# Wider expert slots in the first layer, later key-stack loads, and re-placed small steps in a two-layer cross-attention and expert kernel

### What does this kernel compute?

```python
x = x + L0_xattn(LN(x), ctx, ctx)   # one head, masked softmax over 375 keys, then @ W.T + b
x = x + L0_ffn(LN(x))               # 8 experts, each token to the best one, times its probability
x = x + L1_xattn(LN(x), ctx)        # 16 heads of depth 16: q, k, v projections, softmax, @ Wo.T + bo
x = x + L1_ffn(LN(x))               # 8 experts, two per token, at most 140 tokens per expert

# an expert of the first layer (256 -> 1024 -> 256); tokens are never dropped here
h = gelu(t @ w1[e] + b1[e]); y = h @ w2[e] + b2[e]
out = where(routes == e, y, out) * route_prob_max

# an expert of the second layer
C = int(1.25 * S / E)               # 140; a token whose rank within the expert is over C is dropped
h = relu(xin @ w1[e] + b1[e]); out = (h @ w2[e] + b2[e]) * weight
```

### Which lines change?

- Slots of the first layer hold 168 tokens in place of 140; those of the second layer stay at 140. Both sizes are carried through buffers, transposes, matmuls and scatters.
- The key stacks of batches 0 and 1 are loaded after the last slot's weights (and after the overflow branch), where they stood between the weights of slots 2 to 5.
- The first query pair is projected ahead of keys(2, 0), and is split, saved and loaded in two halves of 8 heads.
- In layer 1's routing, GpSimd does the sum of the hot columns, the token's number and weight, the row and the running count, which VectorE did.
- The dummy matmuls are put between the first heads (three instead of none behind heads 8 to 11), ahead of the first maxima, and between all steps of the last batch's tail; GpSimd's last wait is dropped.

The core of the diff (k is the layer, c an index of half the channels):

```diff
-    CAP = int(1.25 * B * T / NE)
-    HC = CAP // 2
+    CAPS = (int(1.5 * B * T / NE), int(1.25 * B * T / NE))
+    HALF = [n // 2 for n in CAPS]
+    WIDE, HIGH = max(CAPS), max(HALF)
     N_OVER = 6
-    STRIDE = 8 * CAP
+    STRIDE = 8 * CAPS[0]
...
-    HOPS, HOPS2 = 7, 9
+    HOPS, HOPS2 = 7, 7
...
-    SPLITS = [("k", 0), ("k", 1), ("q", 0), ("k", 2), ("q", 1), ("k", 3), ("q", 2), ("k", 4), ("k", 5), ("q", 3), ("k", 6), ("k", 7)]
-    LATE = 6
+    SPLITS = [("k", 0), ("k", 1), ("h", 0), ("h", 1), ("k", 2), ("q", 1), ("k", 3), ("q", 2), ("k", 4), ("k", 5), ("q", 3), ("k", 6), ("k", 7)]
+    LATE = 7
...
+        yT = [ctx[0][:].rearrange("p k d -> p (k d)")[:, 0:DC * n].rearrange("p (c t) -> p c t", c=DC) for n in CAPS]
+        hT = [qsplit[:].rearrange("p u r c t -> p (u r c t)").bitcast(f32)[:, 0:FC * n].rearrange("p (f t) -> p f t", f=FC)
+              for n in CAPS]
...
+        def query_bank(p, o):
+
+            if p == 0:
+                return bank[(5, 7)[o]][:, 0:2 * T]
+            return bank[Q_BANK[p]][:, o * 2 * T:(o + 1) * 2 * T]
...
             def store_queries(p):
-                sp.wait_ge(S["part_l"], nth_split("q", p))
-                sp.dma_start(q_parts[p].rearrange("i c u p t -> p (i c u) t"),
-                             qparts[p % 2].rearrange("p i c (u t) -> p (i c u) t", u=2)).then_inc(S[f"q_saved{p % 2}"], 16)
+                for o in range(DC):
+                    sp.wait_ge(S["part_l"], nth_split("q", p) if p else nth_split("h", o))
+                    saved = S["q_half"] if p == o == 0 else S[f"q_saved{p % 2}"]
+                    sp.dma_start(q_parts[p, o].rearrange("i u p t -> p (i u) t"),
+                                 qparts[p % 2][:, o].rearrange("p i (u t) -> p (i u) t", u=2)).then_inc(saved, 16)
...
             for s in range(2, NE):
-                u, b, g = s % 2, (s - 2) // DC, s % DC
+                u = s % 2
                 sp.wait_ge(F[0]["x_free"], s - 1)
                 load_tokens(0, s, u)
                 sp.wait_ge(F[0]["up"], 4 * (s - 1))
                 load_first(0, s, u)
                 sp.wait_ge(F[0]["down"], s - 1)
                 load_second(0, s, u)
-                if b < 2:
-                    sp.wait_ge(S[f"k_saved{b}"], 16)
-                    load_key_stack(b, g)
...
             overflow(0)
+            for b in range(2):
+                sp.wait_ge(S[f"k_saved{b}"], 16)
+                for g in range(DC):
+                    load_key_stack(b, g)
             for u in range(2):
                 sp.wait_ge(F[0][f"added{u}"], 32 * (NE // 2))
             for n, (a, b) in enumerate(((0, 2), (2, B))):
                 sp.dma_start(gone[:, a:b], acc[0][a * T:b * T, :].rearrange("(b t) d -> t b d", t=T)).then_inc(S[f"x2_in{n}"], 16)
             store_queries(0)
+            sp.wait_ge(S["q_half"], 16)
+            load_query_stack(0, 0)
             sp.wait_ge(S["q_saved0"], 16)
-            for b in range(2):
-                for g in range(DC):
-                    load_query_stack(b, g)
+            load_query_stack(0, 1)
+            for g in range(DC):
+                load_query_stack(1, g)
...
+            def place_hot(b):
+
+                pool.wait_ge(R[1]["step"], b * HOPS2 + 4)
+                pool.tensor_tensor(hot16[:], hot[:, 0], hot[:, 1], ALU.add).then_inc(R[1]["hot"], 1)
+                pool.tensor_scalar(topf[:], topi[:, 0:2], float(CAPS[1]), None, ALU.mult).then_inc(R[1]["place"], 1)
+
+            def place_weight(b, u):
+                for c in range(2):
+                    pool.tensor_copy(xrow[c][u][:, D:D + 1], tokid[:, b:b + 1])
+                pool.wait_ge(R[1]["step"], b * HOPS2 + 5)
+                for c in range(2):
+                    pool.tensor_tensor(xrow[c][u][:, D + 1:D + 2], wexp[:, c:c + 1], rb[:, 0:1], ALU.mult)
+
+            def place_row(b, u):
+
+                pool.wait_ge(R[1]["step"], b * HOPS2 + 7)
+                pool.wait_ge(R[1]["place"], 4 * b + 1)
+                pool.tensor_tensor(ra[:], topf[:], rs[:], ALU.add)
+                pool.tensor_scalar(keep[:], rs[:], float(CAPS[1]), FAR, ALU.is_ge, ALU.mult).then_inc(R[1]["place"], 1)
+                pool.wait_ge(R[1]["place"], 4 * b + 2)
+                pool.tensor_tensor(ra[:], ra[:], keep[:], ALU.add).then_inc(R[1]["place"], 1)
+                pool.wait_ge(R[1]["place"], 4 * b + 3)
+                pool.wait_ge(R[1]["row2"], b + 1)
+                pool.tensor_copy(pos[u][:], ra[:]).then_inc(R[1]["row"], 1)
+
+            def place_seen(b):
+                pool.tensor_tensor(seen[:], seen[:], hot16[:], ALU.add).then_inc(R[1]["place"], 1)
+                pool.wait_ge(R[1]["place"], 4 * b + 4)
+                pool.tensor_copy(seen16[:], seen[:]).then_inc(R[1]["seen"], 1)
...
                 if late:
                     rsqrt(3, b - 1)
+                if late:
+                    place_hot(b - 1)
                 if early:
                     max_parts(b + 1, 0)
                 if late:
+                    place_weight(b - 1, 1 - u)
+                    place_row(b - 1, 1 - u)
                     scatter(b - 1, 1 - u)
+                    place_seen(b - 1)
             rsqrt(3, B - 1)
+            place_hot(B - 1)
+            place_weight(B - 1, 1)
+            place_row(B - 1, 1)
...
-                added(s % 2, s // 2)
+                if s + 1 < NE:
+                    added(s % 2, s // 2)
...
             queries_turn(0)
+            queries(0)
             keys(2, 0)
-            queries(0)
             keys(2, 1)
             queries_turn(1)
             queries(1)
+            pe.wait_ge(S["part_r"], nth_part("h", 1))
             for c in range(DC):
                 last = mm(bank[7][0:T, 0:D], bvT[:, c, :], wT[:, WO, c, :], start=(c == 0), stop=(c == 1))
             last.then_inc(S["bo_ps"], 1)
...
-                if 1 < h < HPC:
-                    keep_clock(1, 5)
+                if h > 1:
+                    keep_clock(1 if h < HPC else 3, 5)
             pe.wait_ge(S["bo_sb"], 1)
             pe.wait_ge(S["consts_made"], 5)
             pe.wait_ge(S["strips_clear"], 1)
-            pe.wait_ge(S["part_r"], nth_part("q", 0))
+            keep_clock(2, 5)
             maxes_turn(0, 0)
...
-            for i in sorted(before_steps):
-                before_steps[i](B - 1, 1)
-                if i == 5:
-                    pe.wait_ge(S["x3"], B)
-                    keep_clock(5)
-                if i == 10:
-                    keep_clock(5)
-            keep_clock(34)
+            keep_clock(2)
+            out_tokens(B - 1, 1)
+            pe.wait_ge(S["h_rinv"], B)
+            keep_clock(1, 5)
+            out_turn(B - 1, 1)
+            keep_clock(2, 5)
+            out_project(B - 1, 1)
+            keep_clock(12, 5)
+            choice_turn(B - 1, 1)
+            keep_clock(2, 5)
+            choice_logits(B - 1, 1)
+            keep_clock(10, 5)
+            choice_ranks(B - 1, 1)
+            keep_clock(34, 5)
...
+            def queries_half(o):
+
+                act.wait_ge(S["q_ps"], o + 1)
+                query_high(0, o).then_inc(S["part_h"], 1)
...
             queries_copy(0)
-            queries_high(0)
-            middle("q", 0)
+            for o in range(DC):
+                queries_half(o)
+                middle("h", o)
+            queries_copy(1)
             keys_high(2)
-            queries_copy(1)
             middle("k", 2)
...
-            rest("q", 0)
+            for o in range(DC):
+                rest("h", o)
+                low("h", o)
             queries_add(2)
-            low("q", 0)
             rest("k", 2)
...
                 hopped(b, 2)
+                if not (isinstance(b, int) and b == 0):
+                    dve.wait_ge(R[1]["seen"], b)
...
-                            12: (lambda b, u, it: choose_hot(b), lambda b, u, it: choose_sum(b)),
-                            14: (lambda b, u, it: place_number(b, u), lambda b, u, it: place_weight(b, u)),
-                            15: (lambda b, u, it: place_ranks(b), lambda b, u, it: place_sum(b)),
-                            16: (lambda b, u, it: place_row(b), lambda b, u, it: place_done(b, u)),
-                            17: (lambda b, u, it: place_seen(b),)}
+                            12: (lambda b, u, it: choose_hot(b),),
+                            14: (lambda b, u, it: choose_share(b),),
+                            15: (lambda b, u, it: place_ranks(b), lambda b, u, it: place_sum(b))}
```

More of the change, by code:

```diff
@@ L91, in build_program @@
         neg_half = sb("neg_half", [T, 1])
[L92 to L93 removed]
+        pad_i = sb("pad_i", [HIGH, 2], i32)
+        empty = sb("empty_rows", [HIGH, 2, RW])
         wT = sb("weights_T", [P, 5, DC, D])
@@ L191, in build_program @@
         S = {n: sem(n) for n in (
-            "passed", "consts_made", "consts_step", "chain", "empty_made", "hide_made",
+            "passed", "consts_made", "consts_step", "chain", "made",
```

(66 more changed lines are left out.)

108 lines of the change are left out of this document (44 added, 64 removed).

### What does the profiler show before the change?

The page is one execution under the profiler, slowest core; times in us unless marked ns, Lnnn a source line. Parts: engine busy times, 40 slices in busy tenths (PEclk is TensorE's granted clock), DMA queues, the critical chain, the costliest instruction groups (busy, mean ns, idle before and its releaser), DMA issues.

```text
span 447.0 us, 9318 instructions
## 1 busy us (share of the span) xinstructions
PE 398.0 (89%) x3435; PEld 336.3 (75%) x3435; DVE 193.9 (43%) x678; ACT 180.5 (40%) x502; POOL 124.6 (28%) x222
## 2 busy tenths in 40 slices
PE   7999889999878998788999999999998789999980
PEld 3767567899878997663877777678776469999970
DVE  4356355421211111277778685777784311112110
ACT  1433235424331423152565565555565104344230
POOL 3544333013210311232421331313321211423422
PEclk9999699999998999899899999999999699999995
DMA  8999002589999850215995687678600015898711
GB/s 254 371 409 356 22 21 59 137 264 299 302 303 320 283 200 4 87 31 145 349 211 132 157 207 164 161 208 206 154 12 15 13 40 202 269 282 302 213 18 13
DMA packets 35117, 80.41 MB, mean 180 GB/s; under 512 B 11106, under 2 KB 22805, under 8 KB 30338
## 3 DMA queue, kind: packets, MB, share of 16 engines
q1 hardware_dynamic: 30882, 74.50, 54.7%
q0 software_dynamic: 4032, 4.97, 4.6%
q10 hardware_dynamic: 160, 0.37, 0.4%
HBM read 66.06 MB, written 15.04 MB: 181 GB/s over the span
## 4 chain that ended last, share of the span: by engine, by line
PE 68%; DVE 12%; DMA 9%; issue 3%; ACT 2%; POOL 2%; SPq 1%; ACTq 0%; DVEq 0%; POOLq 0%
PE bank L861 14%; PE bank L851 12%; DMA xtok<-slot_tokens 7%; PE bank L710 5%; DVE head_max L1729 5%; PE bank L727 4%; PE bank L991 4%; PE bank L962 4%; PE bank L976 3%; PE bank L979 3%; PE bank L654 2%; PE bank L1009 2%; PE bank L751 2%; DMA slot_tokens<-xpair,pos 2%; PE bank L933 2%
## 5 line engine op out<-in xcount | busy, mean ns | idle before, releaser
L851 PE MATMUL bank<-queries_rest,w 128*128 128x140 f32 x576 | 74.1, 283 | 1.3 <-DVE queries_rest L1533 1.3
L861 PE MATMUL bank<-query_split,w 128*128 128x140 f32 x576 | 74.0, 288 | 0.0
L1729 DVE TENSOR_REDUCE head_max<-bank 112x1 f32<-112x375 f32 x128 | 67.1, 540 | 12.9 <-PE bank L962 12.3
L851 PEld LDWEIGHTS bank<-queries_rest,w 128*128 128x128 f32 x576 | 70.8, 190 | 1.6 <-issue 1.6
L861 PEld LDWEIGHTS bank<-query_split,w 128*128 128x128 f32 x576 | 71.5, 194 | 0.0
L1296 ACT ACTIVATE probsT<-bank 125x336 f32<-125x336 f32 x128 | 56.5, 450 | 36.9 <-PE bank L979 35.5
L1219 ACT ACTIVATE query_split<-bank,small 128x140 f32<-128x140 f32 x144 | 46.5, 373 | 45.0 <-PE bank L851 45.0
L1545 DVE TENSOR_SCALAR xpair<-bank,slot_meta 70x256 f32<-70x256 f32 x36 | 15.7, 475 | 83.6 <-PE bank L869 83.6
L962 PE MATMUL bank<-key_stack,query_stack 128*112 128x375 bf16 x128 | 44.0, 348 | 6.5 <-DVE head_max L1729 5.9
L979 PEld LDWEIGHTS bank<-query_stack,key_stack 128*125 128x125 bf16 x384 | 43.0, 139 | 3.0
L979 PE MATMUL bank<-query_stack,key_stack 128*125 128x112 bf16 x384 | 42.5, 221 | 0.0
(11 more groups left out here) (197 smaller groups left out, 567.8 us busy)
## 6 DMA issues: line engine op xcount, KB each, us to landing
w<-in_L_up SPq DMA_DIRECT2D x18, 1024.0 KB, 6.6
w<-in_L_down SPq DMA_DIRECT2D x18, 1024.0 KB, 6.4
key_stack<-key_parts SPq DMA_DIRECT2D x32, 281.2 KB, 4.9
key_parts<-key_split SPq DMA_DIRECT2D x8, 562.5 KB
ctx<-in_ctx_rows SPq DMA_DIRECT2D x8, 384.0 KB, 10.7
key_stack<-key_parts SPq DMA_DIRECT2D x16, 187.5 KB, 4.9
query_stack<-query_parts SPq DMA_DIRECT2D x32, 84.0 KB, 4.1
xtok<-slot_tokens SPq DMA_DIRECT2D x18, 142.2 KB
```

What stands on the lines that cost most here:

```text
L851: last = mm(bank[1 + q][:, r * CAP:(r + 1) * CAP], w1[u][:, c, f * P:(f + 1) * P], xsT[u][:, c, :], start=(c == 0), stop=(c == 1))
L861: last = mm(bank[5][:, d * CAP:(d + 1) * CAP], w2[u][:, f, d * P:(d + 1) * P], hT[:, f, :], start=(f == 0), stop=(f == FC - 1))
L1729: v.tensor_reduce(hmax[g][:, j:j + 1], bank[score_bank(b * NH + h)][0:T, 0:KL], axis=AX.X, op=ALU.max).then_inc(S["h_max"], 1)
```

### How fast was the old version?

| | |
|---|---|
| time, median of 3 | 445.48 us (443.32 to 447.02) |
| the profiled execution | 448.64 us |
| its span | 447.0 us |
| mean granted TensorE clock | 0.956 of full speed |
| TensorE busy | 398.0 us (89%) |
| VectorE / ScalarE / GpSimd busy | 193.9 / 180.5 / 124.6 us |
| first layer's expert slots | 83.9 to 181.5 us |
| second layer's expert slots | 366.9 to 434.8 us |

### What did the forecast say?

TensorE was taken to bound the kernel; 14 us from layer 0's slots + 1.5 from queries + 1 from routing - 0.8 for GpSimd's chain, about 16 us, gave 429.5 us, between 425 and 435.

### Did it help?

Run time went down by 4.2%.

| | before | changed |
|---|---|---|
| first comparison: median of 4 | 445.87 us (443.32 to 447.02) | 431.44 us (425.26 to 434.50) |
| second comparison, other runs: median | 444.36 us (7 runs) | 425.89 us (4 runs, 425.66 to 431.14) |
| ratio to before (95% interval) | | 0.9583 (0.9487 to 0.9679), then 0.9622 (0.954 to 0.9705) |
| profiled executions, span | 447.0 us | 432.3 us and 423.9 us |

The changed kernel is 14.4 us faster by the medians of the first comparison and 18.5 us by those of the second. Two of the four changed runs of the first comparison, 434.24 and 434.50 us, are in a slower state; the median takes them in, and the ratio goes by the other two.

What follows compares the result with a forecast made beforehand.

Steps and rivals of the forecast that it cites:

- The largest term: Layer 0's expert slots: eight wide slots of 10.0 us, no overflow, take 80 us against 93.9; removes 14 us, transfer waits included.
- the smaller terms: Outside layer 0's slots, estimates: first heads 1.5 us forward, lighter VectorE routing 1 us, GpSimd's chain costing 0.8 us, dummies about even.
- two readings: Layer 0's slots: overflow held roughly 25 and 15 tokens at most, under the 28 gained; products scale with columns, 10.0 us per slot.
- The transfer waits: Layer 0's slots: waits behind key stacks end because these 3 MB load while slots 6 and 7 compute; included in 14 us.
- VectorE's lighter routing: Layer 1's head loop: gives 1 us where heads wait for maxima.
- GpSimd's longer chain: Tail ahead of layer 1's experts: more dependent steps on GpSimd cost 0.8 us once.
- Halved query split: Ahead of layer 1's first heads: with the earlier projection, brings the first heads 1.5 us forward.
- Dummies: Behind heads 8 to 11 and in the tail: dummy matmuls cost about as much as the clock gives back.

### Why was the prediction right, and where its parts were not?

Forecast were 429.5 us (425 to 435); measured were 431.44 and, in the second comparison, 425.89 us. The largest term was right; that the total came so near is in part luck, since the smaller terms were off both ways and the stage ahead of the experts moves by more than they do.

**The main cause.** The wider slots, 168 tokens in place of 140, are worth about 14 us. They do away with the two overflow slots of layer 0 and with TensorE's waits for transfers. With slots of 140 put back, and all else of the change kept except that the key stacks stand between the weights as before, the kernel took 439.57 us; with slots of 168 and the key stacks in the same place it took 425.41 us. In the trace the stretch of the first layer's experts falls from 93.2 to 79.5 us. The kernel before took 93.9 us there. The forecast of this term was 14 us; 14.4 us came. It rested on two readings that both held. GpSimd's queue had moved only 0.02 and 0.01 MB in the windows of the overflow slots' scatters, so neither expert could be more than about 25 tokens over 140, and none reached 168; the scatters fell from 20 to 16. And products scale with columns: a fed slot went from 8.37 to 9.89 us (forecast 10.0). The traces split the 13.7 us between these two kernels so: two overflow slots of 9.1 us are gone and eight slots are 1.52 us longer, which leaves 6.0 us; 5.4 us of waits for tokens are gone; and the products behind the longest wait, 5.53 us at a lower clock, took 1.7 us more than the others' 3.86. About 0.6 us is left over. So less than half of the gain is the overflow slots' work, once the wider slots are paid for.

**The transfer waits.** Before the change, loads of layer 1's keys (the key stacks) stood in SyncE's queue between the expert weights, and TensorE waited for what stood behind them. The forecast put the end of these waits down to the key stacks loading later, during slots 6 and 7. They do load there, but that step was wrong, though the sum hid it. With wide slots and the key stacks back between the weights, no wait came back (79.5 us, 425.41 us). With narrow slots and late key stacks, the waits did not go away: the regular slots ran free at 8.37 us each, but the first overflow slot's weights stood behind twelve key-stack transfers and landed 13.8 us after they were issued; the stretch took 97.2 us and the kernel 444.44 us, as long as before the change. What hides the transfers is the longer slot: 1.5 us more of products in each for nearly the same 2 MB of weights.

**VectorE's lighter routing: mis-sized.** Moving routing steps from VectorE to GpSimd was forecast to give 1 us in the loop over layer 1's heads; it gives 3.6 us. With the routing steps back on VectorE the loop took 132.2 us against 128.6, and the kernel 430.02 against 425.89 us. TensorE's waits for head maxima in the profile before summed to 5.9 us; they fell to 2.0 us. The loop fell by 4.6 us in all; the other 1.0 us has no run of its own, and the trace before has a spell at the lower clock (granted 0.50 from 213 to 216 us) where the loop begins. VectorE was only 43% busy over the span, but in the loop it was what the scores waited for. The cost of GpSimd's longer chain was forecast at 0.8 us in the tail. It was 0.6 us there, and 1.7 us more that the forecast left out: the first tokens of layer 1's experts came later, TensorE idled 1.7 to 1.9 us for them in place of 1.1, and the first products then ran in part at the lower clock (5.72 us for the first 32 where they take 4.05 at the full one).

**Halved query split: nothing seen.** Projecting the first pair's queries earlier and splitting them in halves was forecast to bring the first heads 1.5 us forward. The stretch from the last expert results to the first head scores took 27.7 us before and 27.3 to 28.1 us after. The queries are saved 1.3 us earlier (18.2 us behind the turn of the last results in place of 19.5), but in both kernels TensorE also waits, ahead of the first heads, for the split of the second pair of batches, which was not brought forward; in the changed kernel it idles 1.38 us for it. The chain of the changed kernel, faster execution, shows as what ends last a step of the third pair's norm, which VectorE works ahead of that split, and then the split:

```profile
183.46 1.39 POOL ln_rstd L512
...
186.17 0.73 DVE queries_rest L1531 x2
```

No run took the halves alone, so their own effect is read from the traces only.

**Dummies.** Forecast was that they cost about what the clock gives back. By the whole time it holds: with the dummy matmuls put back where they were, the kernel took 425.30 us against 425.89, no difference that the runs can tell. By the stretches, those among the first heads cost 1.2 us (8.7 us in place of 7.5, both at the full clock), and those in the tail bring 1.8 us (19.5 in place of 21.3). The experts behind it are 1.7 us shorter without them (67.3 in place of 69.0), but that is the clock behind the wait for the first tokens, told above: with the dummies kept and GpSimd's chain short, the experts took 67.3 us as well.

**Not foreseen.** The end, from the turn of the last results, fell from 12.8 to 10.4 us in the changed kernel. All variants have GpSimd's last wait dropped and lie at 10.4 to 10.9 us. No run put it back, so that this wait is the cause is likely but not shown.

**The range.** Ahead of the experts, the changed kernel took 81.0 us in one execution and 87.5 us in another, with TensorE's granted clock at 0.50 from 50 to 56 us and from 64 to 70 us in the slower one. That alone spans 6.5 us, more than any small term, and goes far to explain why the first median was above the forecast and the second below it. The kernel before took 83.9 us there, with one such spell (0.69 from 52 to 58 us). So 2.9 us of the difference to the faster execution are clock in a stage that the forecast counted as unchanged; whether the kernel before meets such spells more often, or by chance, no run shows. The stretches behind that stage sum to 18 to 20 us less than before, not 16.

### What carries over to other kernels?

Before pricing a change of a capacity, read from the queue's bytes how full the rare slots are: here that decided whether two slots of 9 us vanish or stay. A stage in which products wait for transfers isn't helped by moving a transfer to its end while something else still queues there; here it was helped by more compute per byte of weights. And an engine's share of the whole span says little: price small steps on it by the waits that it ends within the stage. Ask also what waits at the end of a chain that is made longer: here 0.6 us more of waiting brought a lower clock that cost 1.7 us.

### What did the runs show of the hardware?

- A float32 product of 128x128 on 168 columns took 4.60 us / 16 = 287.5 ns at the full clock, one on 140 columns 3.86 us / 16 = 241 ns: 1.19 for 1.2 times the columns. That is four times the columns at 2.4 GHz (280 and 233 ns) and a little more.
- Whether an idle gap drops the clock isn't fixed. TensorE idled 1.22 to 1.24 us near 60 to 63 us in the kernel before and in both profiled executions of the changed kernel. In the slower execution its projection right behind that gap took 1.92 us (granted clock 0.50 from 64 to 70 us), in the kernel before 1.03 us (1.00). The gap before it, near 49 us, shows the same: 1.49 us idle and then 0.50 in the slower execution, 1.51 us idle and then 1.00 in the faster. From the turn behind the gap (63.58 us) to the values' products it took 11.9 us, in the kernel before 8.7 us. The same page calls the count of cold matmuls at a kernel's start run-variable; these traces show as much in its middle.
- Twelve key-stack transfers took SyncE 8.5 us merely to issue, 0.6 us each and one 1.4 us; a transfer behind them in the queue isn't even issued before that.
